# Gain and shift in the feature copies, dot products from multiplied weights, and the next stage begun in the attention's tail, in an audio tower of ten stages

### Which function is being tuned?

```python
# tok: the clip is normed, and the first third attends to each of the other two
xn = (xcat - mu) * jax.lax.rsqrt(var + LN_EPS) * ln_g + ln_b
q, k, v = x1 @ Wq.T + bq, x2 @ Wk.T + bk, x2 @ Wv.T + bv      # 8 heads of 8
attn = jax.nn.softmax(jnp.einsum('bhid,bhjd->bhij', q, k) * scale, axis=-1)
return out @ Wo.T + bo                                        # the sum of both, for 512 rows
...
# sparse
xn = jnp.tanh(alpha * x) * dyt_w + dyt_b
xp = xn @ w_in.T + b_in                                       # 512 x 128
nrm = jnp.maximum(jnp.linalg.norm(xp, axis=-1, keepdims=True), 1e-12)
xpn = xp / nrm
Q = xpn @ w_q.T + b_q                                         # 512 x 1
K = xpn @ w_k.T + b_k
aw = jax.nn.softmax(jnp.einsum('blk,bmk->blm', Q, K) * kd ** (-0.5), axis=-1)
imp = aw.mean(axis=1)
_, topk_idx = jax.lax.top_k(imp, k)                           # 153 of 512
...                                                           # convolution and scan over the selected rows, put back
```

### Which lines change?

The layer norm's gain and shift in `tok` are no longer applied by VectorE (first clip) and GpSimd (second clip) on the tokens. They are brought into two columns by TensorE at the start and applied where the turned tokens are copied out of PSUM. For the second clip ScalarE writes the normed tokens doubled, and copies all 512 columns of a turn.

In the tail of the attentions of `tok` and `l1`, each engine does the first clip's output product and starts its next stage. The counts of `keep_on` around it change.

In `sparse` the two dot products with `w_q` and `w_k` come from TensorE, by weights that are multiplied once (`w_in` times `w_q`, `w_in` times `w_k`); the second clip's squares are summed by ScalarE; both scalings, both biases and the minimum with its sign take one operation each; a rank is counted over the columns from its own tile on with `is_gt`, over those ahead with `is_ge`.

The values of `tok` and `l1` go to one PSUM bank and are copied in one operation, where there were four; the own scores of `l1` too go to one bank. The second clip's splitting of queries and keys follows one step later.

```diff
@@ -531,7 +533,7 @@
         LATER = {"tok": [("turn", 0), ("turn", 1), ("turn", 2)], "l1": []}
         for st in LATER:
             LATER[st] += [what for what in PIECES[st] if what[0] != "strips"]
-        LATER_STEP = {"tok": 7, "l1": 0}
+        LATER_STEP = {"tok": 5, "l1": 0}
 
         POWER_STEP = 9
 
@@ -570,6 +572,16 @@
         def last(st, name, tile):
             return strips_in_turn(st, name, tile)[-1]
 
+        LEAD = {"tok": "sparse", "l1": "ffn1"}
+        TO_TOKENS_TURNED = {"sparse": 6, "ffn1": 3}
+        TO_FEATURES = {"sparse": 3, "ffn1": 2}
+
+        def advanced(steps, times):
+
+            for _ in range(times):
+                next(steps)
+            return steps
+
         def run_schedule(st, do):
 
 
@@ -578,6 +590,9 @@
                 k = step - LATER_STEP[st]
                 if "h" in do and 0 <= k < len(LATER[st]):
                     do["h"](lanes[1], LATER[st][k])
+                k -= 1
+                if "q" in do and 0 <= k < len(LATER[st]) and LATER[st][k][0] == "qk":
+                    do["q"](lanes[1], LATER[st][k][1])
                 if st == "tok" and "p" in do and step >= POWER_STEP:
                     do["p"](step - POWER_STEP)
 
@@ -590,10 +605,12 @@
                         else:
                             assert k % 4 == 0
                             do[name](k // 4)
+                if "n" in do:
+                    do["n"](step - 4 * units)
 
...
         AT_START, BEFORE_QUERIES = 36, 4
-        BEFORE_TURN = {("sparse", 0): 33, ("ffn0", 0): 10, ("l1", 0): 14, ("ffn1", 0): 22, ("l2", 0): 14, ("l2", 1): 2,
+        BEFORE_TURN = {("sparse", 1): 24, ("ffn0", 0): 10, ("l1", 0): 14, ("ffn1", 1): 16, ("l2", 0): 14, ("l2", 1): 2,
...
@@ -625,21 +642,34 @@
             pe.wait_ge(*set_v.at("zeros"))
             keep_on(heads_t, AT_START)
             pe.wait_ge(early, 16)
+            ps = pair.take_one(pe, "gain")
+            for c, name in enumerate(("t_g", "t_b")):
+                for j in range(2):
+                    mm = pe.matmul(ps[64 * j:64 * j + 64, c:c + 1], W(name), W("ident")[:, 0:1], start=True, stop=True)
+            mm.then_inc(*pair.fill("gain"))
 
             def turn_features(st, L, src):
 
 
                 n = L.n
+                if st == "tok" and n == 1:
+                    ps = pair.take_one(pe, st, n, "turn", src)
+                    pe.wait_ge(*x_turnable.at(n))
+                    for t in range(NT):
+                        mm = pe.transpose(ps[:, P * t:P * t + P], L.ahead[:, src * NT + t, :, :].rearrange("p a d -> p (a d)"), W("ident"))
+                    mm.then_inc(*pair.fill(st, n, "turn", src))
+                    return
...
                 if st == "tok":
-                    pe.wait_ge(*(x_ready.at(n, src // 2) if n == 0 else x_turnable.at(n)))
+                    pe.wait_ge(*x_ready.at(n, src // 2))
...
                 if st == "sparse":
                     pe.wait_ge(scan_loaded, 16)
+                    pe.wait_ge(*set_v.at("dots"))
...
@@ -674,6 +704,12 @@
 
             def values(st, L, src, w, cols):
 
+                if st in ATT:
+                    ps = pair.take_one(pe, st, L.n, "v", src)
+                    for t in range(NT):
+                        mm = tokens_by(pe, ps[:, 64 * t:64 * t + 64], L.xt[src], t, SW(w))
+                    mm.then_inc(*pair.fill(st, L.n, "v", src))
+                    return
...
@@ -801,8 +837,21 @@
                         piece(st, L, what)
                 if st == "tok":
                     keep_on(heads_t, BEFORE_SCORES[st])
+                first_out = out_heads(st, lanes[0], OUT_WEIGHTS[st])
+
+                def next_stage(j):
+
+
+                    if j in (-1, 0):
+                        next(first_out, None)
+                    elif j == 5:
+                        begun.append(advanced(stage_steps(LEAD[st], lanes[0]), 1))
+
                 run_schedule(st, dict(h=lambda L, what: piece(st, L, what), p=double_kernel, m=scores, t=turn_maxima, e=shifted,
-                                      w=weigh, s=turn_outputs))
+                                      w=weigh, s=turn_outputs, n=next_stage))
+                for _ in out_heads(st, lanes[1], OUT_WEIGHTS[st]):
+                    pass
+                begun.append(advanced(stage_steps(LEAD[st], lanes[1]), 1))
 
...
@@ -923,10 +972,14 @@
                 for t in range(NT):
                     mm = tokens_by(pe, ps[:, strip_cols(t, P)], L.xt[0], t, SP("a_in"), t % 2)
                 mm.then_inc(*pair.fill(st, n, "xp"))
+                ps = pair.take_one(pe, st, n, "dots")
+                for t in range(NT):
+                    mm = pe.matmul(ps[:, 2 * t:2 * t + 2], L.xt[0][0:64, t * P:(t + 1) * P], dot_w[0:64, :], start=True, stop=True)
+                mm.then_inc(*pair.fill(st, n, "dots"))
                 yield
 
                 ps = pair.take_one(pe, st, n, "kb")
-                keep_on(ps, 40 if n == 0 else 0)
+                keep_on(ps, 16 if n == 0 else 0)
                 pe.wait_ge(*pe_req.at(st, n, "kdiag"))
                 for t in range(NT):
                     mm = pe.matmul(ps[:, t * P:(t + 1) * P], L.small[:, 1, t, 0:1].broadcast_to([P, P]), W("ident"), start=True, stop=True)
@@ -934,7 +987,7 @@
                 yield
 
                 ps = pair.take_one(pe, st, n, "imp")
-                keep_on(ps, 18 if n == 0 else 0)
+                keep_on(ps, 14 if n == 0 else 0)
                 for t in range(NT):
                     pe.wait_ge(*pe_req.at(st, n, ("recip", t)))
                     mm = pe.matmul(ps, L.small[:, 4, t, 1:2].broadcast_to([P, P]), L.hid[:, t, :], start=t == 0, stop=t == NT - 1)
...
@@ -1314,8 +1372,9 @@
 
                 act.wait_ge(*rstd_ready.at("tok", L.n, "ln"))
                 for t in range(12):
-                    i = act.activation(L.x[:, t, :], L.x[:, t, :], ACT.Identity, bias=L.stat[:, 1, t:t + 1], scale=L.stat[:, 3, t:t + 1])
-                i.then_inc(*x_scaled.inc(L.n))
+                    i = act.activation(L.ahead[:, t, :, :], L.x[:, t, :].unsqueeze(1).broadcast_to([P, 2, 64]), ACT.Identity,
+                                       bias=L.stat[:, 1, t:t + 1], scale=L.stat[:, 3, t:t + 1])
+                i.then_inc(*x_turnable.inc(L.n))
...
@@ -1330,6 +1389,8 @@
                 finish(act, act.activation(strip_bq[:, :], strip_b[:, 0:1], ACT.Copy, scale=0.125), set_a, "strips")
 
             set_up()
+            act.wait_ge(*pair.filled("gain"))
+            finish(act, copy(gain_t[:, :], pair.view_one("gain")[:, 0:2]), pair, "gain")
             fill_strips()
             act.wait_ge(*set_v.at("bias"))
...
@@ -1344,6 +1405,11 @@
 
 
                 act.wait_ge(*pair.filled(st, L.n, "turn", src))
+                if st == "tok":
+                    ps, cols = (pair.view(st, L.n, "turn", src), 256) if L.n == 0 else (pair.view_one(st, L.n, "turn", src), 512)
+                    act.activation(L.xt[src][:, 0:cols], ps[:, 0:cols], ACT.Identity, bias=gain_t[:, 1:2], scale=gain_t[:, 0:1])\
+                        .then_inc(*pair.free(st, L.n, "turn", src))
+                    return
                 ps = pair.view(st, L.n, "turn", src)
                 copy(L.xt[src][:, 0:256], ps[:, 0:256]).then_inc(*pair.free(st, L.n, "turn", src))
...
@@ -1383,13 +1449,31 @@
                     layernorm_sums(lanes[1])
                     layernorm_scale(lanes[1])
                     start_kernel()
-                run_schedule(st, dict(h=lambda L, what: piece(st, L, what), p=double_kernel, e=exponentials, t=shift, o=outputs))
+
+                def next_stage(j):
+
+
+                    if j == -1:
+                        head_rows(st, lanes[0])
+                    elif j == 3:
+                        begun.append(advanced(stage_steps(LEAD[st], lanes[0]), TO_FEATURES[LEAD[st]] - 1))
+                    elif j == 5:
+                        next(begun[0])
+
+                run_schedule(st, dict(h=lambda L, what: piece(st, L, what), p=double_kernel, e=exponentials, t=shift, o=outputs,
+                                      n=next_stage))
+                head_rows(st, lanes[1])
+                begun.append(advanced(stage_steps(LEAD[st], lanes[1]), TO_FEATURES[LEAD[st]]))
 
             def heads_rows(st):
 
                 for L in lanes:
-                    act.wait_ge(*pair.filled(st, L.n, "at"))
-                    copy(L.att[0:64, 0, :], pair.view(st, L.n, "at")[0:64, 0:512]).then_inc(*pair.free(st, L.n, "at"))
+                    head_rows(st, L)
+
+            def head_rows(st, L):
+
+                act.wait_ge(*pair.filled(st, L.n, "at"))
+                copy(L.att[0:64, 0, :], pair.view(st, L.n, "at")[0:64, 0:512]).then_inc(*pair.free(st, L.n, "at"))
 
             def causal_attention():
 
@@ -1476,6 +1560,13 @@
                 yield
                 yield from features(st, L)
                 yield
+                if n == 1:
+                    act.wait_ge(*act_req.at(st, n, "square"))
```

(136 more changed lines are left out.)

40 lines of the change are left out of this document (24 added, 16 removed).

### What does the profiler show before the change?

The page is one execution under the profiler, slowest core; times in us unless marked ns, Lnnn a source line. Parts: engine busy times, 40 slices in busy tenths (PEclk is TensorE's granted clock), DMA queues, the critical chain, the costliest instruction groups (busy, mean ns, idle before and its releaser), DMA issues.

```text
span 617.9 us, 8627 instructions; the slowest of 8 cores (606.8 to 617.9 us)
## 1 busy us (share of the span) xinstructions
PE 527.4 (85%) x3024; PEld 216.8 (35%) x3024; DVE 431.6 (70%) x1190; ACT 278.5 (45%) x636; POOL 69.1 (11%) x71
## 2 busy tenths in 40 slices
PE   7869889998888898889899789986768889887994
PEld 3422222222444444235222152323546422344321
DVE  7798688994686966258999275645545788558556
ACT  2746568678304142422266717151356343262640
POOL 5160000000133031022000010202000100101001
PEclk9868788999899998788799998979698999996998
DMA  7630478730000000006200000000000000000000
GB/s 214 164 93 1 109 193 95 101 74 1 2 1 0 2 1 2 0 1 153 53 1 1 1 2 0 2 0 0 1 2 2 1 1 0 2 0 2 1 1 17
DMA packets 21686, 19.97 MB, mean 32 GB/s; under 512 B 8811, under 2 KB 20843, under 8 KB 21259
## 3 DMA queue, kind: packets, MB, share of 16 engines
q1 hardware_dynamic: 21643, 19.42, 14.4%
HBM read 12.90 MB, written 6.51 MB: 31 GB/s over the span
## 4 chain that ended last, share of the span: by engine, by line
PE 47%; DVE 31%; ACT 11%; issue 5%; POOL 1%; DVEq 0%; ACTq 0%; POOLq 0%
DVE neg_t L2047 11%; PE pair L503 8%; PE heads_bank L786 4%; PE pair L623 3%; ACT prob_t L1361 3%; PE pair L517 3%; PE heads_bank L1108 2%; ACT prob_t L1415 2%; PE heads_bank L1230 2%; PE pair L1018 2%; PE heads_bank L1112 2%; PE heads_bank L1135 2%; PE pair L755 2%; PE pair L774 2%; PE pair L973 1%
## 5 line engine op out<-in xcount | busy, mean ns | idle before, releaser
L2047 DVE TENSOR_REDUCE neg_t<-pair 128x1 f32<-128x512 f32 x167 | 105.9, 683 | 8.3 <-PE pair L755 7.1
L1361 ACT ACTIVATE prob_t<-pair 128x512 f32<-128x512 f32 x161 | 88.9, 607 | 44.4 <-PE pair L774 43.4
L1678 POOL TENSOR_TENSOR stat<-stat,minus_half 128x4 f32<-128x4 f32 (+1 forms) x24 | 27.4, 1142 | 490.9 <-DVE stat L1971 416.8
L623 PE MATMUL pair<-zeros_t 128*128 128x512 bf16 x324 | 76.2, 386 | 1.0 <-DVE rows L2132 0.7
L503 PE MATMUL pair<-xt,w_parts 64*128 64x512 f32 (+2 forms) x204 | 61.6, 715 | 5.7 <-DVE arena L2562 2.9
L2203 DVE TENSOR_TENSOR arena<-arena,pair 128x1024 f32<-128x1024 f32 (+1 forms) x38 | 44.5, 1190 | 25.8 <-PE pair L1018 24.7
L774 PE MATMUL pair<-q_t,arena 64*128 64x512 bf16 x161 | 53.9, 412 | 5.6 <-DVE neg_t L2047 2.9
L786 PE MATMUL heads_bank<-prob_t,arena 128*9 128x512 f32 x384 | 54.7, 644 | 3.7 <-ACT prob_t L1361 3.7
L755 PE MATMUL pair<-arena 64*128 64x512 bf16 x140 | 47.4, 426 | 2.3 <-ACT prob_t L1361 1.8
L623 PEld LDWEIGHTS pair<-zeros_t 128*128 128x128 bf16 x324 | 30.3, 99 | 37.8 <-issue 4.4
L1260 ACT ACTIVATE xt<-pair 128x256 f32<-128x256 f32 x20 | 7.7, 384 | 78.5 <-PE pair L649 78.5
(11 more groups left out here) (396 smaller groups left out, 910.6 us busy)
## 6 DMA issues: line engine op xcount, KB each, us to landing
arena<-spread_rows SPq DMA_DIRECT2D x20, 192.0 KB, 3.8
skew<-kern SPq DMA_DIRECT2D x1, 2264.0 KB, 26.4
w_parts<-in_split SPq DMA_DIRECT2D x2, 1024.0 KB, 8.0
whole<-in_whole SPq DMA_DIRECT2D x1, 1866.5 KB, 10.3
spread_rows<-ahead SPq DMA_DIRECT2D x14, 128.0 KB, 2.6
scan_t<-skew SPq DMA_DIRECT2D x1, 1224.0 KB, 8.3
spread_rows<-ahead SPq DMA_DIRECT2D x6, 192.0 KB, 2.8
w_parts<-in_split SPq DMA_DIRECT2D x1, 960.0 KB, 10.6
```

The source lines that it names most:

```text
L623: pe.matmul(bank[:, 0:512], zeros_t[:, 0:P], zeros_t[:, :], start=True, stop=True)
L1361: act.activation(pb, pair.view_one(st, i, "e", jt, h), ACT.Exp).then_inc(*pair.free(st, i, "e", jt, h))
L1678: finish(pool, pool.tensor_tensor(L.stat[:, 3, a:b], L.stat[:, 2, a:b], minus_half[:, a:b], ALU.pow), rstd_ready, st, L.n, tag)
L2047: dve.tensor_reduce(neg_t[:, b, it, h:h + 1], ps, AX.X, ALU.max, negate=True).then_inc(*pair.free(st, i, "m", it, h))
```

### What were the times without the change?

| | before |
|---|---|
| median of 3 runs | 619.28 us (618.02 to 619.52) |
| the profiled execution's own time | 619.67 us |
| its span (the slowest core, 5) | 617.9 us; all cores 606.8 to 617.9 |
| granted TensorE clock, mean of core 5 | 0.908 |
| PE busy | 527.4 us, 85% (multiplications by zeros in it) |
| DVE busy | 431.6 us, 70% |
| ACT busy | 278.5 us, 45% |
| POOL busy | 69.1 us, 11% |
| the chain that ended last | PE 47%, DVE 31%, ACT 11%, issue 5% |

### Faster or slower?

Faster: a run takes 3.4% less time than it did.

The changed kernel takes 597.55 us (median of 4 runs, 597.4 to 598.8), the kernel before beside it 618.65 us: a ratio of 0.9663, 95% interval 0.9642 to 0.9683. That is 21.1 us less. Executions in which the granted clock of some cores fell to a mean of 0.80 to 0.89 over the whole span are left out of the times given, and on one chip that was every execution of the changed kernel (610.3 to 623.5 us), while six of seven of the kernel before took 617.6 to 619.9 us there.

The account below looks back on a forecast made before the run. VectorE was taken as the limit of the sparse stage, from 173 to 192 us. Gains at four places summed to 18.5 us of 619.3, rounded up to 19 for smaller evictions, giving 600 us, range 592 to 609.

Parts of the forecast that it names:

- GpSimd held VectorE in the first unit: First attention unit: both GpSimd broadcast operations leave, so three conversions from 35.6 to 41.9 end near 36.6; about 5 us.
- The sparse stage: VectorE is the limit from 173 to 192 us; dot products, squares, scalings, minima and counts shrink: 8 of 10 us.
- The tail of the first attention: End of first attention: the first clip's part of the chain runs in the tail, where VectorE idles; about 3 us.
- The tail of `l1`: End of the third stage's attention: same overlap; 2 us counted, since the second clip's chain stays serial.
- The start: Very start: two VectorE multiplications per group leave, but turns wait for dummy matmuls and ScalarE's copies for gain columns; 0.5 us.
- The term put in for nothing: Smaller VectorE evictions of values: the sum of 18.5 us was rounded up to 19 for them.
- The feared loss: Expert stages: fewer dummy matmuls and new gaps drop TensorE to its low clock, losing over 19 us; about 623 us, slower 0.02.

Follow-up runs that it names:

- two parts undone together: Changed kernel with the second clip's split and pieces in old steps, plus old banks and copies of `tok` values and second clip's turns: 600.58 us.

### Why was the prediction right, and where its terms were off?

The prediction was 600 us, 592 to 609; measured were 597.55 us. The mechanisms that it named are those that the runs show, but one term was left out and others were off, and part of the closeness of the sum is luck: its terms make 18.5 us, and what it left out and what it put in for nothing stand against each other.

**The main cause of the 21.1 us is four separate gains**, no one of which makes half. Each was undone alone in the changed kernel and read at one moment, the opening of the stage `l2` behind `ffn1`, by when 18.8 us are gained on the median core: the sparse stage's arithmetic 6.4 us, GpSimd's two broadcast operations that are gone 4.8, the next stage begun in the tails of the attentions 4.7, the schedule of the second clip's turns, projections and splits 2.4. They add to 18.3 us. That this comes so near is in part luck: up to the end of `tok` the four make 6.2 us where 8.0 are gained, and behind it 12.1 where 10.8 are gained. So the sum is good to 1 to 2 us, and about 1.8 us gained in the first attention are not explained by a part undone; the shorter start (below), which no run put back, can be half of it. Another sign of the same size: two parts undone together lost 1.7 us there, and one by one 2.4 and -1.6. Behind that mark another 0.6 us is gained on the median core (19.4 in all); the rest of the 21.1 us is the slowest core coming nearer to the median.

**GpSimd held VectorE in the first unit** (forecast: 5 us). Right. Before, a 128x16 operation of VectorE took 3.44 us beside a 3.41 us one of GpSimd; now it takes 0.18. With two GpSimd operations of the same sizes put back, writing where nobody reads, VectorE's took 1.74 and 3.30 us again and the kernel 604.04 us; 4.6 to 5.4 us stayed on the median core. The Trainium skill, page SBUF — State Buffer, section Who interferes with whom, has this as a rule: a VectorE instruction with two SBUF inputs contends with a GpSimd one that reads SBUF, and which of the two blocks is decided by the order of issue. By that rule, the trace agrees: the operations that lasted 1.74 and 3.30 us beside GpSimd's 1.80 and 3.45 have two SBUF inputs and began after them. But two inputs are not what marks a held operation in these traces: before the change a cast with one input took 1.83 us beside the 1.80 us operation, and another 0.99 us beside a 0.95 us clearing of a buffer, where a cast otherwise takes 0.21. The maxima, which VectorE reads from PSUM, kept their 0.68 us beside a 2.27 us power and beside the clearings; none ran beside the two broadcast operations.

**The sparse stage** (forecast: 8 of the 10 us that VectorE is freed of). Measured: with the old arithmetic put back, the second clip's ranks (the counts that pick 153 of 512 rows) come 6.8 us late, and within each core the stage takes 39.6 us instead of 31.9. So the size was near, 7.6 us by the second reading. The parts came out differently. Dot products, squares, scalings and minima gave 6.0 us, where the forecast counted 9.3 of work that leaves VectorE, and the counts 1.6, where it had 1. The forecast named ScalarE's exponentials as what would then bound; the stretch from the first of them to the first count was 6.57 us before and is 6.83 now, so they took at most 0.3 us of the gain. About 2 us went to two powers of GpSimd in series, 1.02 and 1.01 us: VectorE now reaches them for both clips at nearly the same time and stands idle 1.06 and 0.91 us before its next products.

**The tail of the first attention** (forecast: 3 us) gave 2.6 us at the ranks: 4.2 us behind the units, less 1.6 in the last two units, which the forecast had taken for free because VectorE idles there. TensorE's and ScalarE's inserted steps are in line with the last exponentials. **The tail of `l1`** (forecast: 2 us) gave 1.5.

**The start** (forecast: 0.5 us) gave about 0.9 us on the median core: the first maxima begin at 24.8 instead of 25.7 us. No run put this part back.

**The term left out: the schedule.** The forecast named the later split of the second clip's queries and keys and the earlier turns and projections nowhere in its sum. They give 2.4 us: with both undone the second unit took 23.8 us instead of 18.8, by a wait of VectorE for ScalarE and a TensorE whose granted clock then fell to a mean of 0.63. With the split alone in its old step 2.3 us were lost, but in the first unit, and the second stayed as it was; the pieces alone in their old steps cost nothing that lasted. **The term put in for nothing** was the 0.5 us for smaller copies of values: with those of `tok` as before, and the second clip's turns too, the kernel took 597.23 us.

**The feared loss** (fewer dummy matmuls, low clock in the expert stages, 623 us) did not come in the times given: the slowest core's granted clock rose from 0.908 to 0.927, and the first stretch of `ffn0` that it would have hit, from the opening of `ffn0` to that of `l1`, took 35.5 to 35.7 us on all cores where it took 32.5 to 37.2 before. The kernel with the next stage not begun in the tails shows that the danger is real: there this stretch took 32.4 us on one core and 40.3 on another.

### What carries over to other kernels?

Before an off-path GpSimd operation is called free, look at what VectorE runs at the same time: beside it a 0.2 us operation with two SBUF inputs lasted as long as the 3.4 us one, a cast as long as the 1.8 us one, and on the chain that was worth 5 us. When work leaves the engine that binds, name the next wait (here two 1.0 us powers of another engine) before the freed microseconds are counted. Schedule changes that hide one another's effect have to be undone together as well as alone: alone, one cost nothing and the other showed up in another unit. And parts undone one by one are to be added at more than one mark: here their sum was right at the last and off by 1.8 us at an earlier one.

### What did the runs show that was not expected?

The cores run one program on data of one shape, yet differ by where TensorE's granted clock falls. In the kernel with the next stage not begun in the attention's tail, core 4 took 32.5 us from the opening of `ffn0` to that of `l1`, core 5 took 40.3. Core 4, from 222 us (columns: stretch, us, busy time of PE, PEld (TensorE's weight loads), DVE, ACT, POOL, the granted clock, DMA share and GB/s):

```profile
222.00:232.00 10.00, 8.38 (x52) 4.56 (x52) 7.73 (x51) 1.85 (x5) 2.18 (x2) 0.81 0.01 2
232.00:242.00 10.00, 7.48 (x22) 2.09 (x20) 4.64 (x44) 5.77 (x12) 0.00 (x0) 0.85 0.00 1
242.00:252.00 10.00, 9.27 (x46) 3.08 (x44) 3.52 (x4) 3.82 (x7) 0.00 (x0) 1.00 0.00 0
```

Core 5, the same stretches:

```profile
222.00:232.00 10.00, 8.54 (x55) 4.66 (x55) 7.73 (x49) 1.73 (x5) 2.17 (x2) 0.82 0.01 2
232.00:242.00 10.00, 7.48 (x19) 2.41 (x16) 4.43 (x45) 4.77 (x11) 0.00 (x0) 0.67 0.00 1
242.00:252.00 10.00, 10.00 (x20) 2.05 (x19) 1.50 (x2) 3.27 (x5) 0.00 (x0) 0.50 0.00 0
```

TensorE and VectorE have nearly the same busy time on both up to 242 us, with a mean clock of 0.85 and 0.67 in the middle stretch; then core 4 is granted the full clock for 10 us and core 5 half of it. Since the metric is the slowest core, three of its four runs came out at 607.5 us and one at 600.25, while the median core of the profiled run lost only 3.5 us of its span. In the changed kernel as first measured all eight cores took 35.5 to 35.7 us there. So the slowest core's time overstates a part undone: the four parts cost 6.5, 7.5, 10.0 and 6.8 us by it, and 4.8, 6.4, 4.7 and 2.3 us on the median core at the opening of `l2`. What decides for a core which clock it meets stays open; it was not tried.
